# Expert weight loads on ScalarE's DMA queue, and the output projections' row permutation issued behind the first stacking

**Profiler page.** One profiled execution on the slowest core, in us unless ns is written; L12 is line 12 of the kernel. 1 busy time (PEld: TensorE's weight loads), 2 busy tenths in 40 slices (PEclk: granted clock), 3 DMA queues, 4 the chain that ended last, 5 costly groups with the idle time before them and its releaser, 6 DMA issues.

```text
span 545.4 us, 12095 instructions
## 1 busy us (share of the span) xinstructions
PE 468.4 (86%) x3970; PEld 330.2 (61%) x3970; DVE 420.0 (77%) x1094; ACT 277.8 (51%) x585; POOL 148.0 (27%) x213
## 2 busy tenths in 40 slices
PE   3185979998998999999999999898999999989646
PEld 2164656855686559745786559655785568645324
DVE  6697379897888789797888779788889788846480
ACT  2321734368534673278435773377436753567034
POOL 4032304520253114510253014510452025301000
PEclk9997969999999999999999999999999999999779
DMA  6450014001310022001310122003200121000200
GB/s 193 143 164 2 2 49 136 17 1 48 113 51 2 20 108 78 2 0 51 120 37 1 33 95 78 2 1 102 90 16 1 48 112 41 4 4 2 69 2 11
DMA packets 30773, 27.94 MB, mean 51 GB/s; under 512 B 5273, under 2 KB 28025, under 8 KB 29721
## 3 DMA queue, kind: packets, MB, share of 16 engines
q1 hardware_dynamic: 30744, 27.58, 16.0%
HBM read 21.04 MB, written 6.66 MB: 51 GB/s over the span
## 4 chain that ended last, share of the span: by engine, by line
PE 44%; issue 20%; DVE 20%; ACT 6%; SPq 4%; DMA 3%; POOL 3%; POOLq 0%; DVEq 0%; ACTq 0%
PE acc L699 7%; DVE nm L1115 6%; PE pvb L605 5%; PE ring L575 5%; PE side L686 5%; PE side L688 4%; PE side L687 4%; PE side L706 3%; ACT ex L838 3%; PE ring L586 2%; DVE hu L1128 2%; DVE fv L951 2%; PE acc L739 2%; SPq L449 1%; PE side L565 1%
## 5 line engine op out<-in xcount | busy, mean ns | idle before, releaser
L1115 DVE TENSOR_REDUCE nm<-ring 128x2 f32<-128x512 f32 x256 | 162.1, 682 | 17.8 <-PE ring L575 14.8
L838 ACT ACTIVATE ex<-ring 128x512 f32<-128x512 f32 x256 | 136.3, 608 | 28.8 <-PE ring L586 27.7
L910 POOL TENSOR_TENSOR hT<-hu,pb 128x256 f32<-128x256 f32 x128 | 93.6, 740 | 90.7 <-DVE hu L1128 46.9
L853 ACT ACTIVATE sg<-side 128x256 f32<-128x256 f32 x128 | 49.1, 384 | 118.8 <-PE side L688 115.6
L575 PE MATMUL ring<-kst,qst 128*128 128x256 f16 x512 | 92.8, 285 | 15.6 <-DMA kst<-k_d 11.2
L586 PE MATMUL ring<-qst,kst 128*128 128x256 f16 x512 | 87.4, 278 | 8.7 <-DMA qst<-m_d 4.9
L686 PE MATMUL side<-xT,wgu 128*128 128x256 f16 x256 | 71.1, 278 | 13.7 <-DVE hu L1128 13.7
L575 PEld LDWEIGHTS ring<-kst,qst 128*128 128x128 f16 x512 | 44.1, 100 | 46.4 <-DVE nm L1115 18.7
L1128 DVE TENSOR_TENSOR hu<-side,sg 128x256 f32<-128x256 f32 x128 | 53.1, 421 | 23.6 <-ACT sg L853 20.2
L699 PE MATMUL acc<-wdn,hT 128*128 128x128 f32 x512 | 70.2, 278 | 1.1 <-POOL hT L910 1.1
L687 PE MATMUL side<-xT,wgu 128*128 128x256 f16 x256 | 70.7, 276 | 0.0
(11 more groups left out here) (145 smaller groups left out, 583.9 us busy)
## 6 DMA issues: line engine op xcount, KB each, us to landing
pb<-p_d SPq DMA_DIRECT2D x8, 1024.0 KB, 4.6
qst<-q_d SPq DMA_DIRECT2D x64, 52.0 KB
q_d<-qk SPq DMA_DIRECT2D x16, 192.0 KB, 2.6
kst<-k_d SPq DMA_DIRECT2D x64, 48.0 KB
wgu<-in_wgu_dram SPq DMA_DIRECT2D x1, 2048.0 KB, 8.3
k_d<-qk SPq DMA_DIRECT2D x8, 192.0 KB, 2.4
xin<-in_x_dram SPq DMA_DIRECT2D x8, 128.0 KB, 2.2
out_dram<-xout SPq DMA_DIRECT2D x8, 128.0 KB, 2.0
```

Of the source, the lines that this page charges most:

```text
L838: act.activation(ex[:, g, n % GRP, :, :], ring[h][:], ACT.Exp, scale=SCALE[l]).then_inc(ring_read[h], 1)
L853: act.activation(sg[:, n % HB, :], bank[:, 0:TOK], ACT.Silu, scale=1.0 / W_UP).then_inc(sg_set, 1)
L910: pool.tensor_tensor(hT[:, n % HB, :], hu[:, n % HB, :], pb[:, n // FC, :], ALU.mult).then_inc(hT_set, 1)
L1115: dve.tensor_reduce(nm[l][:, n % GRP, n // GRP, :], ring[h][:], AX_X, ALU.max, negate=True).then_inc(ring_read[h], 1)
```

**Timings so far.**

| what | value |
|---|---|
| time, median of 3 runs | 549.07 us (547.27 to 549.08) |
| the profiled execution's own time | 547.25 us |
| its span | 545.4 us |
| TensorE busy | 468.4 us (86%) |
| VectorE busy | 420.0 us (77%) |
| ScalarE busy | 277.8 us (51%) |
| GpSimd busy | 148.0 us (27%) |
| HBM read, written | 21.04 MB, 6.66 MB |

**Computes.**

```python
# block 0: 16 heads of 8 over 4 shared K/V heads; top-2 of 8 experts, FF 256
xn = _layernorm(x)
x = x + _L0_attn_ref(xn, wq, bq, wk, bk, wv, bv, wo, bo) + _L0_ffn_ref(xn, gate_w, gate_up_w, down_w)
# block 1: 16 heads of 8 with rotary embedding; 4-bit quantized SwiGLU, width 352
xn = _layernorm(x)
x = x + _L1_attn_ref(xn, Wq, bq, Wk, bk, Wv, bv, Wo) + _L1_ffn_ref(xn, w_gate, w_up, w_down)
...
# inside _L0_attn_ref
out = jnp.einsum('bghns,bhsd->bghnd', softmax(q @ k.T * scaling), v)
return out.transpose(0, 3, 2, 1, 4).reshape(b, n, D_MODEL) @ wo.T + bo
# inside _L0_ffn_ref
gate_up = jnp.einsum('nd,edh->enh', x_flat, gate_up_w)
hidden = jax.nn.silu(gate_out) * up_out
expert_out = jnp.einsum('enf,efd->end', hidden, down_w)
```

**Change tried.** The loads `wgu`, `bo` and `wdn` are issued by ScalarE, after its first activation, where they were issued by SyncE after the seven early loads. The two `wo_d` copies and the `bv_d` copy are issued by SyncE right behind `stack_qk` of the front section, where they were issued ahead of the zeros for `q_d`. The loads, their sizes and their semaphores are unchanged.

```diff
@@ block.sync
             sp.dma_start(xin[:], x_v[0]).then_inc(x_loaded, 16)
-            for n, (dst, src) in enumerate(loads[:SOON]):
-                sp.dma_start(dst, src).then_inc(early_in if n < EARLY else experts_in, 16)
-
-            for l in range(2):
-                sp.dma_start(wo_d[l].rearrange("(a b d) n -> a b (d n)", b=2, d=HD),
-                             a[f"wo{l}"].rearrange("(b a d) n -> a b (d n)", b=2, d=HD)).then_inc(ways_turned, 16)
-            sp.dma_start(bv_d.rearrange("(a b d) c -> a b (d c)", b=2, d=HD),
-                         a["cols"].rearrange("(b a d) c -> a b (d c)", b=2, d=HD)).then_inc(ways_turned, 16)
+            for dst, src in loads[:EARLY]:
+                sp.dma_start(dst, src).then_inc(early_in, 16)
 
             sp.wait_ge(zeros_set, 1)
...
                         stack_qk(0, i + 1, (side_read[h], v), last_turned(sec, 0))
+                        if sec.kind == "front":
+
+                            for w in range(2):
+                                sp.dma_start(wo_d[w].rearrange("(a b d) n -> a b (d n)", b=2, d=HD),
+                                             a[f"wo{w}"].rearrange("(b a d) n -> a b (d n)", b=2, d=HD)
+                                             ).then_inc(ways_turned, 16)
+                            sp.dma_start(bv_d.rearrange("(a b d) c -> a b (d c)", b=2, d=HD),
+                                         a["cols"].rearrange("(b a d) c -> a b (d c)", b=2, d=HD)
+                                         ).then_inc(ways_turned, 16)
...
@@ block.scalar
             act.activation(unused[:, 3:4], half[:, 0:1], ACT.Exp)
+            for dst, src in loads[EARLY:SOON]:
+                act.dma_start(dst, src).then_inc(experts_in, 16)
             act.wait_ge(early_in, EARLY_IN)
```

**After the run.** Slower: a run takes 1.2% more time than it did.

The kernel became slower: 554.26 us (553.63 to 556.15, 4 runs) against 548.62 us before (4 runs), a ratio of 1.0117 with a 95% interval of 1.0096 to 1.0138. The profiled execution after took 553.63 us, with a span of 551.8 us against 545.4.

The account below looks back on a forecast made before the run. The prediction took SyncE's sequence of DMA issues to bound the first 25 us. 2.1 us gained at the store of q, less 0.7 us for the weights' traffic, left 1.4 us: 547.5 us, between 545.2 and 549.4.

Parts of the forecast that it names:

- The first permutation copy's 6.87 us: On SyncE's early issues: this time, against 0.67 us for the second copy, was read as waiting for room behind queued expert weights.
- 2.0 us had been forecast: On SyncE behind the stacking, queue drained: two permutation copies at about 0.67 us each and the bias copy as much.
- the store of q is next bound by VectorE's last constant: At the store of q: the constant, set at 15.62 us, would let it go about 2.1 us before its former 17.78.
- The weights beside the early loads cost 0.7 us: At the early loads TensorE and VectorE wait for: 2 MB flowing beside them costs 0.7 us, guessed between 0 and 2.
- The weights land about 2 us sooner: At the expert weights: VectorE's split, which ran to 25.55 us, moves forward by about as much and isn't the new bound.
- The router's store goes out about when it did: Behind the stacking: it stays near 23.68 us despite the copies, and the experts' first products don't gain.
- An earlier store of q reaches the end in full: From the scores to the kernel's end: the order of work stays the same, so 1.4 us, a quarter per cent, arrives.
- If the 6.87 us are the copy's own form of transfer: Rival at the router's spread: about 7 us late, experts' products stall, about 553 us; slower by over 0.5% had chance 0.08.

**Why the prediction was wrong.**

The main cause of the measured outcome: the 3.2 MB of expert weights, issued over ScalarE's queue from 0.88 us on, shared the DMA engines with the small early loads, and TensorE's first work and the constants that VectorE sets wait for the last of those. It had landed at 13.63 us instead of 6.04. With the permutation copies put back to their old place and only the weights left on ScalarE's queue the kernel still took 554.04 us, against 548.07 before. With the weights put back on SyncE it took 548.44 us, and with them still on ScalarE's queue but held until the early loads had landed, 549.31 us. With only 1.1 MB of them on ScalarE's queue from the start the early loads had landed at 8.72 us, and it took 548.86 us.

The forecast was 547.5 us, between 545.2 and 549.4: 2.1 us gained at the store of q, less 0.7 us for the weights' traffic, so 1.4 us. From 549.07 us that gives 547.7, slightly more than the time named. It measured 554.26 us. The prediction, step by step:

- *The first permutation copy's 6.87 us are a wait for room behind the queued weights, not its own cost.* Right. Behind the stacking the two copies took 1.48 us to issue and the bias copy 0.64, for which 2.0 us had been forecast. With the weights back on SyncE the long issue, 8.52 us for two, fell on the stores of the zeros instead. With only the 2 MB of `wgu` queued there the same two took 0.81 us.
- *With the copies gone, the store of q is next bound by VectorE's last constant, 2.1 us earlier than the store went before.* The bound is right: the store went out at 23.28 us, 0.07 us after the constant. But the constant itself had moved from 15.62 to 23.21 us.
- *The weights beside the early loads cost 0.7 us, a guess between 0 and 2.* This is the step that failed. It measured 7.59 us, eleven times the term. A term of 7.59 in the same sum, 2.1 less 7.59, gives 5.5 us lost at the store, which is what was measured there (5.50 us), and the median rose by 5.6 us. Two things had been overlooked. The prediction names 2 MB and small loads, and counts no packets: 3.2 MB went over ScalarE's queue, from 3 to 5 us it alone was served, and from 8 to 10 us SyncE's queue moved 367 packets, one for each of the 362 large ones, where it had moved 772 in 2 us before. Why nothing of it was served from 3 to 5 us stays open. And the weights don't leave after ScalarE's first activation, as the place in the code suggests. ScalarE's sequencer issued `wgu` at 0.88 us, 1.16 us ahead of that activation and ahead of all seven early loads; only the input's load was issued before it.
- *The weights land about 2 us sooner, so their split into f16 halves on ScalarE and VectorE moves forward.* Half right: `wdn` landed 12.9 us after its issue at 2.19 us, so at 15.1 us, against 17.5 before (5.89 + 11.6). But ScalarE began the split at 19.75 us, against 17.47 before, behind earlier work that had itself waited for the early loads.
- *The router's store goes out about when it did, at 23.68 us.* Wrong by 7.7 us. It went at 31.41 us: 5.5 us inherited, and 2.2 us from the copies ahead of it. The copies also hold back all loads that SyncE issues later, which the prediction put at nothing: in the profiles the quantisation of the second block's weights waited for the last of them and started at 44.30 us, against 43.54 with the copies back in their old place. In the times (554.26 and 554.04 us) this can't be told apart.
- *An earlier store of q reaches the end in full.* Not confirmed. With ScalarE's issue of the weights held until the early loads had landed, the store came 0.71 us and the scores 0.53 us earlier than before, yet the kernel took 549.31 us against 548.07. In that run the weights landed 2 us later, and VectorE's maxima of the scores started behind its split of them, at 27.53 us against 25.87. What the store's gain is worth with the weights on time was not run.
- *If the 6.87 us are the copy's own form of transfer, the router's data come about 7 us late and the kernel takes about 553 us.* The time came near by luck: the copies took 1.48 us in their new place, and with them back in the old one the kernel still took 554.04 us.

The Trainium skill, "DMA: Bandwidth & Descriptors", section "Issuing engines are not separate DMA queues", says that transfers started by the scalar, sync or gpsimd engine run on the same 16 DMA engines and interleave, and that starting them from several saves only the time on the sequencer. The traces agree on the engines: from 8 to 10 us the two queues moved 367 and 362 packets and took 16.1 and 80.5% of the same 16 engines. Its section "Queues, rings and completion order" says that each DMA engine takes turns between the queues it has work for at packet granularity, a packet there being typically 9 to 17 descriptors. The profile may count other pieces: from 3 to 5 us it has 273 for 0.56 MB, some 2 KB each. The equal counts from 6 to 11 us (823 and 846) fit such turns, but the 2 us in which SyncE's queue moved nothing do not, and no run here tested it.

**What to carry to other kernels.**

Here a second queue added no DMA engines: what it carried was served beside, and for a time ahead of, the small loads that the first work waits for, at 2.4 us of delay for each MB. The first 2 us of that were hidden by slack. If a bulk load moves to another queue, hold it until the urgent ones have landed, and then check that it still arrives in time for its own reader. The long DMA issue behind 3.2 MB of queued weights fell on whichever issue came next, so moving that instruction away only handed the wait on. And an issue that is moved behind a store holds back all that its sequencer issues after it, not only the next transfer.

**What the runs showed of the hardware.**

- A DMA issue of ScalarE ran ahead of an activation that precedes it in the program: `wgu` was issued at 0.88 us while the activation's table load ran (0.74 to 2.02 us), the activation itself at 2.04 us. `wdn` was issued at 2.19 us.
- From 6 to 11 us two queues with work got nearly equal numbers of packets, 823 and 846, though those of one carried 0.14 MB and those of the other 1.50 MB. It doesn't hold everywhere: from 3 to 5 us the queue with the small loads moved none beside 273, and with 1.1 MB on the second queue the counts from 4 to 6 us were 227 and 305.
- The input's own load, issued just ahead of `wgu`, was hardly touched: its first reader started at 3.19 us against 2.91. `ident`, issued 0.5 us behind it, took 6.1 us to land against 2.0. With `bo` and `wdn` first on the second queue in place of `wgu`, the input's reader started at 4.41 us.
- SyncE's issues of the seven early loads took 0.43 to 0.92 us each with the weights on ScalarE's queue, against 0.43 to 0.45 before.
- Behind 3.2 MB queued on SyncE the next issue took 6.87 us in the kernel before, where it was a copy. With the copies moved away the next two, stores of zeros, took 8.52 us together. Behind 2 MB those two took 0.81 us; they began 2.2 us after the end of the issue ahead of them.
